# Gates multiplied into the last weights of an adaLN block, and bias products moved behind the last projection

### What does this kernel compute?

```python
# x (2, 512, 512); 32 query heads, 8 key/value heads, head size 128; silu(c) @ wmod gives the six modulations
sa, ca, ga, sb, cb, gb = (mod[:, 0], mod[:, 1], mod[:, 2], mod[:, 3], mod[:, 4], mod[:, 5])
ga = (2 * (ga >= 0) - 1) * jnp.maximum(jnp.abs(ga), 0.25)
gb = (2 * (gb >= 0) - 1) * jnp.maximum(jnp.abs(gb), 0.25)
h = _layernorm(x) * (1 + ca) + sa
x = x + ga * attention(h, wq, wk, wv, wo)      # rope, causal softmax; last step is out @ wo
h = _layernorm(x) * (1 + cb) + sb
x12 = h @ w12.T + b12; x1, x2 = split(x12)
x = x + gb * ((silu(x1) * x2) @ w3.T + b3)
```

### What does the change do?

The ring of wo gets five units. The four bias products of b12 that stood before the last projection stand behind it, and five of the ten warming products behind them are dropped. GpSimd multiplies units 14 and 15 of wo by gate 0 in place, ahead of its last low part, and the whole of w3 by gate 1 behind it; ScalarE's high parts of these units wait for that. VectorE's multiplies by the gates behind the last projection (its part in out_bank keeps its own) and behind the down-projection go.

```diff
-WQ_RING, WO_RING = 6, 4
+WQ_RING, WO_RING = 6, 5
...
             attend(KV - 1)
-            pe.wait_ge(bias_lo, 1)
-            pe.wait_ge(pick_made, 1)
-            pe.wait_ge(maxed, NT * KV)
-            pe.wait_ge(mod_read, 3)
-            add_bias(0, gate_bank, slice(0, FF))
-            add_bias(1, value_banks[0], HALVES[0])
             pe.wait_ge(attn_made, KV)
             pe.wait_ge(wo_lo, 2 * KV - 1)
             pe.wait_ge(wo_lo_last, 1)
...
                 last.then_inc(wo_made, 1)
+            pe.wait_ge(bias_lo, 1)
+            pe.wait_ge(pick_made, 1)
+            pe.wait_ge(maxed, NT * KV)
+            pe.wait_ge(mod_read, 3)
+            add_bias(0, gate_bank, slice(0, FF))
+            add_bias(1, value_banks[0], HALVES[0])
...
-            warm(10, ones_f[:, :], t_banks[1])
+            warm(5, ones_f[:, :], t_banks[1])
...
-            pe.wait_ge(w3_in, 16)
+            pe.wait_ge(w3_gated, 1)
...
             for n, cols in enumerate(HALVES):
                 dve.wait_ge(wo_made, 2 * KV - 1 + n)
-                nc.vector.tensor_tensor(gated[:, cols], last_banks[n][:, cols], gates[0][:, cols], ALU.mult).then_inc(out_read, 1)
+                last = nc.vector.tensor_tensor(x1[:, cols], x1[:, cols], last_banks[n][:, cols], ALU.add).then_inc(out_read, 1)
                 dve.wait_ge(out_read, n + 2)
-                link(nc.vector.tensor_tensor(x1[:, cols], x1[:, cols], gated[:, cols], ALU.add))
                 last = nc.vector.bn_stats(stats[:, n, :], x1[:, cols])
...
                 dve.wait_ge(down_made, n + 1)
-                link(nc.vector.tensor_tensor(gated[:, cols], down_banks[n][:, cols], gates[1][:, cols], ALU.mult))
-                nc.vector.tensor_tensor(x1[:, cols], x1[:, cols], gated[:, cols], ALU.add).then_inc(y_made, 1)
+                nc.vector.tensor_tensor(x1[:, cols], x1[:, cols], down_banks[n][:, cols], ALU.add).then_inc(y_made, 1)
...
             def wo_high(w):
                 act.wait_ge(*wo_done(w))
+                if w >= 2 * KV - 2:
+                    act.wait_ge(wo_gated, w - 2 * KV + 3)
...
+            def gate_wo(w):
+                pool.wait_ge(*wo_done(w))
+                nc.gpsimd.tensor_tensor(wo_raw[:, w % WO_RING, :, :], wo_raw[:, w % WO_RING, :, :],
+                                        gates[0][:, :].unsqueeze(1).broadcast_to([P, REP // 2, HID]),
+                                        ALU.mult).then_inc(wo_gated, 1)
+            def gate_w3():
+                pool.wait_ge(w3_in, 16)
+                nc.gpsimd.tensor_tensor(w3_s[:, :, :], w3_s[:, :, :], gates[1][:, :].unsqueeze(1).broadcast_to([P, KC, HID]),
+                                        ALU.mult).then_inc(w3_gated, 1)
...
+            pool.wait_ge(mod_read, 2)
+            gate_wo(2 * KV - 2)
+            gate_wo(2 * KV - 1)
             wo_low(2 * KV - 2)
+            gate_w3()
```

More of the change, by code:

```diff
@@ L149, in adaln_block @@
         wo_hi, wo_lo, wo_lo_last = sem("wo_hi"), sem("wo_lo"), sem("wo_lo_last")
+        wo_gated, w3_gated = sem("wo_gated"), sem("w3_gated")
         mod_scaled, mod_made, mod_read, gate_scaled = sem("mod_scaled"), sem("mod_made"), sem("mod_read"), sem("gate_scaled")
```

### What does the profiler show before the change?

The page is one execution under the profiler, slowest core; times in us unless marked ns, Lnnn a source line. Parts: engine busy times, 40 slices in busy tenths (PEclk is TensorE's granted clock), DMA queues, the critical chain, the costliest instruction groups (busy, mean ns, idle before and its releaser), DMA issues.

```text
span 183.7 us, 2638 instructions; the slowest of 8 cores (182.2 to 184.0 us)
## 1 busy us (share of the span) xinstructions
PE 175.1 (95%) x852; PEld 132.7 (72%) x852; DVE 106.4 (58%) x278; ACT 116.7 (64%) x244; POOL 104.0 (57%) x73
## 2 busy tenths in 40 slices
PE   6997999999979999999999999999999999899993
PEld 3486787674856886798588769758767988787672
DVE  1651750768764753493466546776774955688113
ACT  2348854366889679766947885854965688633410
POOL 1005502792949986968796599787589393500000
PEclk9999999999999999999999999999999999999999
DMA  4999984059999936962867489585186270000001
GB/s 120 300 249 395 337 272 130 0 118 257 301 317 338 350 154 180 293 236 70 248 231 230 124 241 322 175 209 196 29 210 219 57 205 27 0 2 5 0 0 57
DMA packets 8948, 33.08 MB, mean 180 GB/s; under 512 B 995, under 2 KB 1251, under 8 KB 8038
## 3 DMA queue, kind: packets, MB, share of 16 engines
q1 hardware_dynamic: 8934, 32.91, 58.3%
HBM read 32.65 MB, written 0.26 MB: 179 GB/s over the span
## 4 chain that ended last, share of the span: by engine, by line
PE 82%; DMA 6%; DVE 4%; ACT 4%; issue 2%; SPq 1%; ACTq 0%
PE q_bank L402 11%; PE out_bank L466 10%; PE kv_bank L378 10%; PE s_bank L429 7%; PE o_bank L452 7%; DMA wv_raw<-wv_dram 6%; PE t_bank L440 5%; PE kv_bank L392 5%; PE s_bank L361 3%; PE s_bank L614 3%; PE q_bank L410 2%; PE q_bank L347 2%; PE kv_bank L338 2%; PE o_bank L392 2%; PE out_bank L361 1%
## 5 line engine op out<-in xcount | busy, mean ns | idle before, releaser
L1140 POOL TENSOR_TENSOR wo_lo<-wo_raw,wo_hi 128x1024 fp32r<-128x1024 f32 x15 | 36.1, 2422 | 5.1 <-ACT wo_hi L912 5.1
L402 PE MATMUL q_bank<-wq,h_own 128*128 128x512 f32 x56 | 25.2, 592 | 0.0
L954 ACT ACTIVATE probs<-probs,neg_max 128x512 f32<-128x512 f32 (+3 forms) x32 | 17.8, 556 | 9.4 <-DVE neg_max L724 9.4
L1116 POOL TENSOR_TENSOR wv_lo<-wv_raw,wv_hi 128x512 fp32r<-128x512 f32 x8 | 10.5, 1320 | 21.3 <-ACT wv_hi L912 21.3
L641 DVE TENSOR_TENSOR pT_lo<-t_bank,pT_hi 128x512 fp32r<-128x512 f32 (+3 forms) x32 | 15.5, 486 | 10.5 <-ACT pT_hi L912 10.5
L402 PEld LDWEIGHTS q_bank<-wq,h_own 128*128 128x128 f32 x56 | 10.5, 190 | 10.0 <-issue 10.0
L975 ACT ACTIVATE probs<-probs,row_inv 128x512 f32<-128x512 f32 (+3 forms) x32 | 17.2, 559 | 0.7 <-DVE row_inv L732 0.7
L912 ACT ACTIVATE wo_hi<-wo_raw 128x1024 fp32r<-128x1024 f32 x16 | 16.9, 1059 | 0.8 <-PE out_bank L466 0.8
L912 ACT ACTIVATE pT_hi<-t_bank 128x512 fp32r<-128x512 f32 (+3 forms) x32 | 13.9, 438 | 1.9 <-PE t_bank L440 1.9
L1131 POOL TENSOR_TENSOR kT_lo<-k_cos,kT_hi 128x512 fp32r<-128x512 f32 x8 | 10.3, 1286 | 7.7 <-ACT kT_hi L912 7.7
L440 PE MATMUL t_bank<-ident_sb,probs 128*128 128x128 f32 x80 | 14.0, 276 | 0.3 <-ACT probs L975 0.3
(11 more groups left out here) (237 smaller groups left out, 467.2 us busy)
## 6 DMA issues: line engine op xcount, KB each, us to landing
wq<-wq_dram SPq DMA_DIRECT2D x16, 512.0 KB, 11.2
wo_raw<-wo_dram SPq DMA_DIRECT2D x16, 512.0 KB, 5.5
wmod_sb<-wmod_late_dram SPq DMA_DIRECT2D x4, 1024.0 KB, 7.2
wmod_sc_sb<-wmod_sc_dram SPq DMA_DIRECT2D x4, 512.0 KB, 12.1
wv_raw<-wv_dram SPq DMA_DIRECT2D x4, 512.0 KB, 8.5
wk_raw<-wk_dram SPq DMA_DIRECT2D x8, 256.0 KB, 7.4
w_first<-w_dram SPq DMA_DIRECT2D x1, 1024.0 KB, 11.5
wv_raw<-w_dram SPq DMA_DIRECT2D x1, 1024.0 KB, 8.8
```

Source lines behind the costliest of these rows:

```text
L402: last = pe.matmul(q_bank[:, :], h_own[:, k, :], wq_s[:, (2 * g + u) % WQ_RING, k % 2, :], start=(k == 0), stop=(k == KC - 1))
L954: nc.scalar.activation(probs[t][:, :], probs[t][:, :], ACT.Exp, bias=neg_max[:, t:t + 1], scale=-1.0, accum_out=row_sum[:, t:t + 1]).then_ ...
L1116: nc.gpsimd.tensor_tensor(parts[1][at], parts[RAW][at], as_f32(parts[0][at]), ALU.subtract).then_inc(done, 1)
L1140: nc.gpsimd.tensor_tensor(wo_s[1][:, w % WO_RING, :, :], wo_raw[:, w % WO_RING, :, :], as_f32(wo_s[0][:, w % 2, :, :]), ALU.subtract).then ...
```

### How fast was the old version?

| | |
|---|---|
| time, median of 3 runs (lowest to highest) | 186.46 us (185.71 to 188.38) |
| profiled execution: span on the page; all cores | 183.7 us; 182.2 to 184.0 us |
| granted TensorE clock, median of each die | 1.000 and 1.000 |
| busy: PE, PEld, DVE | 175.1 (95%), 132.7 (72%), 106.4 (58%) us |
| busy: ACT, POOL | 116.7 (64%), 104.0 (57%) us |
| chain that ended last | PE 82%, DMA 6%, DVE 4%, ACT 4% |

### What was expected?

TensorE bounds the kernel until head group 7 is attended, then one chain alternating between TensorE, VectorE and ScalarE. Gains of 0.8 + 0.45 = 1.25 us of 186.46 give 185.2 us, range 184.2 to 186.5.

### What happened to the run time?

Change in run time: +2.3%.

The kernel became slower, and by more than the range allowed: the change took 191.04 us (median of 4 runs, 190.35 to 192.02), the kernel before beside it 187.25 us (185.71 to 188.38). The ratio is 1.0226, with a 95% interval of 1.017 to 1.028; the forecast was 185.2 us, with 184.2 to 186.5 as the range. The interval does not settle whether the loss is over 2%. Ratios are of undisturbed runs alone and medians of all runs, so the two can differ a little.

The account below looks back on a forecast made before the run.

Parts of the forecast that it names:

- The multiply of w3 costs nothing: On GpSimd behind its last wo_lo: the multiply runs from 160.7 to about 165.5 us, long before w3 is used.
- The forecast took 2.13 as what the instruction costs: VectorE's wo_lo ahead of the last projection: ends near 158.85 + 0.6 + 2.13 = 161.6 us.
- the moved bias products: Behind the last projection: they fall into the time that ten warming products filled, so they cost nothing.
- The other terms: In the tail: 0.8 us less before the layer norm and 0.45 us from the dropped last multiply.
- GpSimd's two multiplies of wo by gate 0: Ahead of GpSimd's last wo_lo: 2.4 us each, half of 4.76, with gated units ready at 155.85 and 158.25.
- the feared doubling: GpSimd's broadcast-gate multiplies take 4.8 us each, projection starts at 166.2, kernel about 189.5 us; slower by over 2%: 0.06.
- The projection began 0.4 us sooner: Last projection, without the four bias products ahead: starts at 161.65 instead of 162.13 and ends 0.45 us sooner.
- a later start: ScalarE's wo_hi of unit 15 begins at about 158.35 instead of 157.75, 0.6 us later, and VectorE's wo_lo follows it.
- the statistics of the layer norm: Ahead of the layer norm: the add can begin at about 164.95 instead of 165.74, 0.8 us less.
- The end of the last add: End of the kernel: 0.8 us before the layer norm plus 0.45 us in the last step, 1.25 us in all.
- the last multiply: Last step, behind the down-projection: VectorE's multiply of the second half (180.92, 0.42 us) goes, gaining 0.45 us.
- the ring of five: Units of wo: likely has both gated units landed in time; the middle gains little, since TensorE is full there.

### Why was the prediction wrong?

The forecast was a gain of 1.25 us, to 185.2 us; the kernel lost 2.3% (1.017 to 1.028), some 4.2 us of 186.5. The main cause, shown by runs: GpSimd's multiply of w3 by gate 1, right behind its last subtraction for wo, holds up VectorE's add of two SBUF tiles ahead of the layer norm. The add took 3.61 us in place of 0.69, TensorE ran dry for 2.46 us, and its granted clock stood at 0.50 for about 6.8 us. With only that multiply moved behind the add of the b3 part, the kernel took 184.83 us, 0.993 of the kernel before; with only that multiply put on the kernel before, 190.79 us, 1.024 of it.

Point by point:

- **The multiply of w3 costs nothing, since w3 is used much later.** This is the step that failed; the multiply cost a wait of 2.9 us on the critical path, and the clock with it. The forecast asked when its result was wanted, and not what else wanted SBUF meanwhile. The Trainium skill's page "SBUF — State Buffer", section "Who interferes with whom", has the rule: two SBUF inputs on VectorE against a GpSimd instruction that reads SBUF, and the loser waits for the whole instruction. Three runs agree: the add took 3.6 us beside one multiply of 128x2048, 1.57 us beside four of 128x512, and 0.69 us beside the large one when its second input lay in PSUM. With the second input in PSUM and all else as in the change, the kernel took 0.997 of the kernel before.
- **The sign was in the rows of the kernel before.** VectorE's low part of wo took 2.13 us there for 1,024 elements a row, while 512 elements took 0.69. It began at 158.85, GpSimd's own low part ended at 157.51 + 2.39 = 159.90, and VectorE ended at 160.98, 1.08 us after GpSimd. The forecast took 2.13 as what the instruction costs; about half was a wait.
- **TensorE's clock was left out.** This is the second term that the forecast put at nothing. The forecast said that the moved bias products fill the time of the cut warming products, and they do: with the multiply of w3 late, there was no gap and the clock stayed at 1.00. But it gave no price to a late layer norm. With 15 warming products in place of five and all else as in the change, the ratio fell from 1.0226 to 1.009: about 2.5 us for the clock. The 3.0 us from there to 0.993, the ratio with the multiply of w3 late, are the wait. The Trainium skill's page "TensorE: Matmul & The Clock Gate", section "What's actually happening", says that the gate follows how busy the array has been recently and has two rates, 1.2 and 2.4 GHz; the 0.50 and 1.00 seen here agree.
- **The other terms came out, one of them partly by luck.** GpSimd's two multiplies of wo by gate 0 took 4.74 us, where 2.4 us each was estimated, and a broadcast gate costs nothing extra, so the feared doubling, with 189.5 us, didn't occur. The projection began 0.4 us sooner, where 0.45 was forecast. The luck is there: the forecast added the 2.13 us of VectorE's low part to a later start, but in the change too that low part ended 1.08 us behind GpSimd's (162.40 and 161.32), so GpSimd's end set it. Against the same point GpSimd's end had moved by 0.6 us, which happens to be what the forecast had added. Measured from VectorE's last low parts of the probabilities (157.73 before, 158.69 with w3 late), the statistics of the layer norm came after 8.93 us before and 8.04 us with w3 late: 0.9 us less, where 0.8 was forecast. The end of the last add moved from 24.07 to 22.72 us after the same point, 1.35 us less, where 1.25 was forecast.
- **The balance of the change.** From the same point on the slowest core, the statistics came after 10.56 us in the change, 1.63 more than before; the slow clock added 2.2 us and the last multiply gave 0.45 back, which makes 3.4 us. The measured times say 4.2 us, with 3.2 to 5.3 as the interval; on other cores of the same execution the slow clock added up to 3.3 us.

What stays open: the ring of five was not tried by itself; that the sum comes out at 1.3 us with the w3 multiply moved leaves it little room. Open too is why the clock falls on some cores and not on others at the same gap, and why it costs one core more than another. With the w3 multiply alone on the kernel before, five to seven cores of eight fell at a gap of 2.0 us; with the multiply in pieces, none to two at 0.45 us.

### What carries over to other kernels?

Work moved to an idle GpSimd was not free here, because a VectorE instruction on the critical path read two SBUF tiles while it ran. Look for such an instruction first. Three ways out were tried: to start the GpSimd work behind the chain (0.993 of the kernel before, the only gain clear of noise), to put one input of the VectorE instruction in PSUM (0.997), and to cut the GpSimd instruction into pieces (0.998, with the clock falling on a core in half of the runs). A VectorE row that is much longer than its shape asks and ends shortly after a GpSimd row (0.54 us after for 512 elements, 1.08 for 1,024) holds a wait; it is not what the instruction costs. In a tail where TensorE waits for a chain, a late chain can be paid twice, once in time and once in clock, so leave warming products with some margin.

### What did the runs show of the hardware?

- The hold-up goes both ways: GpSimd's 128x2048 multiply took 4.52 us alone and 5.56 to 5.61 us when it began while VectorE's two-input subtract was under way; VectorE's 128x512 add took 3.61 us in place of 0.69 when it came second.
- A gap of TensorE of 0.45 us, in a tail that had been idle for about 1.2 us some microseconds earlier, was followed on one core by a clock of 0.50 from about 167.5 us to 174.3, while a core with the same gap kept 1.00. In the change, with 2.46 to 2.53 us, all eight cores fell. With a gap of 0.24 to 0.31 us behind 15 warming products none did, in ten runs. The fall can come in the gap or behind it: at 168.9 us on the slowest core of the change, 0.5 us into the gap, and at 170.9 us on the slowest core with the w3 multiply alone, 0.7 us after its gap of 2.0 us had ended.
- A gate broadcast along the free dimension cost GpSimd nothing: 2.37 us for each 128x1024 multiply, beside 2.40 for the subtract.
